# Last stage of a decoder block on one core: variance and centring on VectorE, a block turned in halves, clipped parts joined, two sums on other engines

## What was changed

The last tile's variance gets its factor and addend in one VectorE instruction, and GpSimd only raises it to the power; in that time VectorE centres the row and multiplies it by gamma, and one more instruction scales it and adds beta. The last block of `x3` is turned in two halves of 256 rows, the first ahead of the last tile, each into one bank; the banks of the last two units change places. For blocks 1 to 3 VectorE joins `over` and `under` into one tile, `min(x + low bound, over)`, so that TensorE has one correction matmul where it had two. Units 1 and 3 are scaled by ScalarE out of PSUM and added to `x` by GpSimd. The orders on TensorE and VectorE are changed to fit. The declarations of five semaphores are left out below.

```diff
@@ -1183,9 +1183,13 @@
     t_bank = [banks(psum, n) for n in (4, 5, 7)]
     y_bank = banks(psum, 6)
     v_bank = {4: banks(psum, 6), 5: banks(psum, 7), 6: banks(psum, 5)}
-    x_bank = [[banks(psum, n) for n in pair] for pair in ((0, 1), (2, 3), (4, 5), (6, 7))]
+    x_bank = [[banks(psum, n) for n in pair] for pair in ((0, 1), (2, 3), (4, 5))]
+    half_bank = [banks(psum, n).rearrange("p (c t) -> p c t", c=EC) for n in (7, 6)]
     UNITS = TILES // 2
-    out_bank = [banks(psum, u) for u in range(UNITS)]
+    out_bank = [banks(psum, u) for u in (0, 1, 2, 3, 4, 5, 7, 6)]
+    POOL_ADDS = (1, 3)
+    MERGED = (1, 2, 3)
+    scaled = zeros[:, 0:len(POOL_ADDS) * BLK].rearrange("p (n t) -> p n t", n=len(POOL_ADDS))
     top_row, top_all = banks(psum, 5)[0:1, 0:P], banks(psum, 5)[:, P:P + 1]
 
     mask_loaded, rows_loaded = keep["mask_loaded"], keep["rows_loaded"]
...
@@ -1253,7 +1262,10 @@
 
             out = io["out"].rearrange("(u t p) e -> u p t e", p=P, t=2)
             for u in range(UNITS):
-                sp.wait_ge(out_added, u + 1)
+                if u in POOL_ADDS:
+                    sp.wait_ge(pool_added, POOL_ADDS.index(u) + 1)
+                else:
+                    sp.wait_ge(out_added, u + 1 - len([v for v in POOL_ADDS if v < u]))
                 sp.dma_start(out[u], x[:, 2 * u:2 * u + 2, :]).then_inc(out_sent, 16)
             sp.wait_ge(out_sent, 16 * UNITS)
 
@@ -1306,12 +1318,20 @@
                     lower_query(i + 2, h)
                 if not first:
                     finish(i - 1)
-                measure(i)
+                if not last:
+                    measure(i)
 
             pool.wait_ge(rows_loaded, 32)
             for h in range(2):
                 fill(h, h)
             pairs(pool, body)
+
+            pool.wait_ge(var_ready, 1)
+            nc.gpsimd.tensor_tensor(scale[:, :], vb[:, :], consts[:, 2:3], ALU.pow).then_inc(pool_step, 1)
+            for n, u in enumerate(POOL_ADDS):
+                rows = x[:, 2 * u:2 * u + 2, :].rearrange("p t e -> p (t e)")
+                pool.wait_ge(out_scaled, n + 1)
+                nc.gpsimd.tensor_tensor(rows, rows, scaled[:, n, :], ALU.add).then_inc(pool_added, 1)
 
         @block.vector
         def _(dve):
@@ -1348,14 +1368,30 @@
                 nc.vector.tensor_tensor(x3_low[tb][:, c, :], x3_t[:, tb, c, :], x3_high[:, tb, c, :].bitcast(F32),
                                         ALU.subtract).then_inc(x3_rest, 1)
 
+            def rest_of_half(n):
+                tb, cols = NB - 1, slice(n * 2 * P, (n + 1) * 2 * P)
+                dve.wait_ge(x3_cut, tb * EC + n + 1)
+                dve.wait_ge(x3_copied, tb * EC + n + 1)
+                nc.vector.tensor_tensor(x3_low[tb][:, :, cols], x3_t[:, tb, :, cols],
+                                        x3_high[:, tb, :, cols].bitcast(F32), ALU.subtract).then_inc(x3_rest, 1)
+
+            def centre_last_rows():
+                i = TILES - 1
+                dve.wait_ge(mv_done, i + 1)
+                nc.vector.tensor_scalar(vb[:, :], mv[:, 1:2], 1.0 + FFN_LN_EPS, LN_EPS * FFN_LN_EPS,
+                                        ALU.mult, ALU.add).then_inc(var_ready, 1)
+                dve.wait_ge(zg_done, i)
+                nc.vector.scalar_tensor_tensor(out=z[:, :], in0=x[:, i, :], scalar=mv[:, 0:1], in1=gamma[:, :],
+                                               op0=ALU.subtract, op1=ALU.mult).then_inc(centred, 1)
+
             def last_rows():
                 i = TILES - 1
-                dve.wait_ge(z_done, i + 1)
+                dve.wait_ge(pool_step, i * POOL_STEPS + 1)
+                dve.wait_ge(centred, 1)
                 dve.sem_inc(waits_met, 1)
-                nc.vector.tensor_tensor(z[:, :], z[:, :], gamma[:, :], ALU.mult).then_inc(last_row, 1)
+                nc.vector.scalar_tensor_tensor(out=x3[:, i, :], in0=z[:, :], scalar=scale[:, :], in1=beta[:, :],
+                                               op0=ALU.mult, op1=ALU.add).then_inc(last_row, 1)
                 dve.wait_ge(last_row, 1)
-                nc.vector.tensor_tensor(x3[:, i, :], z[:, :], beta[:, :], ALU.add).then_inc(last_row, 1)
-                dve.wait_ge(last_row, 2)
                 nc.vector.tensor_reduce(abs_max[:, i:i + 1], x3[:, i, :], axis=AX_X, op=ALU.max,
                                         apply_absolute_value=True).then_inc(abs_done, 1)
                 dve.wait_ge(abs_done, TILES)
@@ -1365,6 +1401,13 @@
                 dve.wait_ge(x3_copied, tb * EC + EC)
                 nc.vector.tensor_scalar(under[:, tb, :, :], x3_t[:, tb, :, :], bound[:, 0:1], 0.0,
                                         ALU.add, ALU.min).then_inc(under_done, 1)
+
+            def whole_excess(tb):
+                dve.wait_ge(x3_copied, tb * EC + EC)
+                dve.wait_ge(over_done, tb + 1)
+                nc.vector.scalar_tensor_tensor(out=under[:, tb, :, :], in0=x3_t[:, tb, :, :], scalar=bound[:, 0:1],
+                                               in1=over[:, tb, :, :], op0=ALU.add,
+                                               op1=ALU.min).then_inc(excess_done, 1)
 
             def add_out(u):
                 dve.wait_ge(out_ready, u + 1)
@@ -1420,27 +1463,28 @@
                                         v_parts[0:rows, tiles[0]:tiles[0] + m, 0, :].bitcast(F32),
                                         ALU.subtract).then_inc(v_low, 1)
             pairs(dve, body)
-            for c in range(EC):
-                rest_of_rows(2, c)
+            centre_last_rows()
             largest(TILES - 2)
-            scale_row(TILES - 1)
             last_rows()
+            rest_of_rows(2, 0)
             dve.wait_ge(top_turned, 1)
             nc.vector.tensor_reduce(top_1[:, :], top_row, axis=AX_X, op=ALU.max).then_inc(top_found, 1)
-            rest_of_rows(NB - 1, 0)
+            rest_of_rows(2, 1)
             dve.wait_ge(top_everywhere, 1)
             for n in range(2):
                 nc.vector.tensor_scalar(bound[:, n:n + 1], top_all, (1 - 2 * n) * (QB - FFN_EPS) / QB, None,
                                         ALU.mult).then_inc(bound_done, 1)
-            rest_of_rows(NB - 1, 1)
+            rest_of_half(0)
             dve.wait_ge(bound_done, 2)
             lower_bound(0)
-            lower_bound(1)
-            for tb in range(NB):
-                for u in range(2):
-                    add_out(2 * tb + u)
-                if tb + 2 < NB:
-                    lower_bound(tb + 2)
+            rest_of_half(1)
+            whole_excess(1)
+            add_out(0)
+            whole_excess(2)
+            whole_excess(3)
+            for u in range(1, UNITS):
+                if u not in POOL_ADDS:
+                    add_out(u)
 
         @block.scalar
         def _(act):
@@ -1478,16 +1522,25 @@
                                      ACT.Copy).then_inc(v_high, 1)
             exponential(0, 0)
             pairs(act, body)
-            for tb in range(NB):
+            for tb in range(NB - 1):
                 for c in range(EC):
                     act.wait_ge(x3_turned, tb * EC + c + 1)
                     nc.scalar.activation(x3_high[:, tb, c, :], x_bank[tb][c], ACT.Copy).then_inc(x3_cut, 1)
                     nc.scalar.activation(x3_t[:, tb, c, :], x_bank[tb][c], ACT.Copy).then_inc(x3_copied, 1)
+            for n in range(2):
+                tb, cols = NB - 1, slice(n * 2 * P, (n + 1) * 2 * P)
+                act.wait_ge(x3_turned, tb * EC + n + 1)
+                nc.scalar.activation(x3_high[:, tb, :, cols], half_bank[n], ACT.Copy).then_inc(x3_cut, 1)
+                nc.scalar.activation(x3_t[:, tb, :, cols], half_bank[n], ACT.Copy).then_inc(x3_copied, 1)
             act.wait_ge(bound_done, 2)
             act.wait_ge(x3_copied, NB * EC)
             for tb in range(NB):
                 nc.scalar.activation(over[:, tb, :, :], x3_t[:, tb, :, :], ACT.Relu,
                                      bias=bound[:, 1:2]).then_inc(over_done, 1)
+            for n, u in enumerate(POOL_ADDS):
+                act.wait_ge(out_ready, u + 1)
+                nc.scalar.activation(scaled[:, n, :], out_bank[u], ACT.Copy,
+                                     scale=keep["beta"][:, :]).then_inc(out_scaled, 1)
 
         @block.tensor
         def _(pe):
@@ -1506,19 +1559,28 @@
                 if part == 1:
                     last.then_inc(e_ready, 1)
 
+            def turn_half(n):
+                pe.wait_ge(xn3_done, min(NB * TPB - 2 + 2 * n, TILES - 1))
+                for k in range(2 * n, 2 * n + 2):
+                    for c in range(EC):
+                        last_x = nc.tensor.transpose(half_bank[n][:, c, k % 2 * P:(k % 2 + 1) * P],
+                                                     x3[:, (NB - 1) * TPB + k, c * P:(c + 1) * P], ident[:, :])
+                last_x.then_inc(x3_turned, 1)
+
             def turn_rows(tb):
-                pe.wait_ge(xn3_done, min((tb + 1) * TPB, TILES - 1))
+                pe.wait_ge(xn3_done, (tb + 1) * TPB)
```

(48 more changed lines are left out.)

## What the kernel has to compute

```python
x = x + attn(_layernorm(x), ...)            # 16 heads, a mask by pages of 64
x = x + xattn(_layernorm(x), ctx, mask, ...)  # 1601 keys, one head of 1024
x = x + ffn(_layernorm(x), weight, ln_gamma, ln_beta)

def ffn(x, weight, ln_gamma, ln_beta):      # LN_EPS = 0.001, EPS = 1e-05, QB = 128.0
    mu, var = mean(x), var(x)               # of each row
    xn = (x - mu) * rsqrt(var + LN_EPS) * ln_gamma + ln_beta
    beta = mean(abs(weight))
    w_q = clip(round(weight / (beta + EPS)), -1.0, 1.0)
    gamma = max(abs(xn))                    # over all tokens and features
    xq = clip(xn * QB / gamma, -QB + EPS, QB - EPS)
    return (xq @ w_q) * (gamma * beta / QB)
```

## The kernel as it stood

| what | us |
|---|---|
| median time of three runs | 806.59 |
| span of the profiled execution | 803.3 |
| TensorE busy | 745.3 (93%) |
| VectorE busy | 619.4 (77%) |
| ScalarE busy | 427.0 (53%) |
| GpSimd busy | 150.2 (19%) |
| mean and variance of the last tile are there (start of L1412, its length) | 783.09, 0.18 |
| GpSimd's three steps on the variance of the last tile (L1270, L1272, L1274) | 0.59, 0.52, 0.55 |
| the last tile's row is ready (start of L1357, its length) | 786.23, 0.43 |
| the largest value of each partition is known (start of L1362, its length) | 787.14, 0.17 |
| both bounds are known (start of L1433, length of both) | 789.22, 0.22 |
| TensorE on the last weighing and the corrections | 789.49 to 799.83 |
| first and last write of the result are issued | 794.3, 800.6 |

### Its profile

One profiled execution on the slowest core, in us unless ns is written; L12 is line 12 of the kernel. 1 busy time (PEld: TensorE's weight loads), 2 busy tenths in 40 slices (PEclk: granted clock), 3 DMA queues, 4 the chain that ended last, 5 costly groups with the idle time before them and its releaser, 6 DMA issues. The chain is left out here.

```text
span 803.3 us, 12189 instructions
## 1 busy us (share of the span) xinstructions
PE 745.3 (93%) x4329; PEld 397.5 (49%) x4329; DVE 619.4 (77%) x1107; ACT 427.0 (53%) x879; POOL 150.2 (19%) x171
## 2 busy tenths in 40 slices
PE   8874797999999999999999997989999999999997
PEld 5431232333223333223333332258767999999986
DVE  4899687888998889999888863036754788888886
ACT  1552363676567776656777775951233333333353
POOL 2564000000000000000000000002314455555520
PEclk9986698899999999999999998999999999999999
DMA  7797331020000000000090000030001222222103
GB/s 207 197 284 214 65 106 40 2 67 27 27 2 1 1 2 1 1 1 1 5 301 1 1 1 2 1 112 4 1 1 42 83 82 82 82 82 82 41 1 105
DMA packets 27152, 47.32 MB, mean 59 GB/s; under 512 B 6112, under 2 KB 23008, under 8 KB 26336
## 3 DMA queue, kind: packets, MB, share of 16 engines
q1 hardware_dynamic: 25184, 43.94, 18.3%
q10 hardware_dynamic: 1920, 2.75, 1.2%
HBM read 38.16 MB, written 8.39 MB: 58 GB/s over the span
## 5 line engine op out<-in xcount | busy, mean ns | idle before, releaser
L496 DVE TENSOR_REDUCE part_max<-psum 128x1 f32<-128x512 f32 (+3 forms) x560 | 341.5, 669 | 54.8 <-PE psum L682 49.7
L601 ACT ACTIVATE probs<-psum 128x512 f32<-128x512 f32 (+3 forms) x640 | 293.7, 540 | 155.2 <-PE psum L707 154.2
L682 PE MATMUL psum<-k_stack,q_stack 96*128 96x512 bf16 (+4 forms) x640 | 214.8, 364 | 18.6 <-DVE psum L482 11.3
L707 PE MATMUL psum<-q_stack,k_stack 98*128 98x512 bf16 (+4 forms) x640 | 202.3, 357 | 13.2 <-DMA q_stack<-shift 11.5
L719 PE MATMUL psum<-probs,v_all 128*17 128x512 f32 (+3 forms) x1280 | 149.3, 539 | 0.3
L682 PEld LDWEIGHTS psum<-k_stack,q_stack 96*128 96x128 bf16 (+1 forms) x640 | 60.1, 99 | 171.6 <-DVE part_max L496 121.1
L707 PEld LDWEIGHTS psum<-q_stack,k_stack 98*128 98x128 bf16 (+1 forms) x640 | 60.9, 99 | 94.4 <-ACT probs L601 39.2
L890 POOL MEMSET eps<- 128x4 f32 x1 | 0.1, 102 | 459.2 <-POOLq L283 459.2
L1503 PE MATMUL psum<-ctx_part,qc_part 128*128 128x402 f32 x384 | 77.2, 350 | 1.8 <-PEq L875 1.8
L1579 PE MATMUL psum<-v_parts,p_part 128*128 128x512 f32 (+3 forms) x416 | 77.3, 342 | 0.0
L1503 PEld LDWEIGHTS psum<-ctx_part,qc_part 128*128 128x128 f32 x384 | 69.6, 189 | 3.3 <-issue 2.6
(11 more groups left out here) (146 smaller groups left out, 681.0 us busy)
## 6 DMA issues: line engine op xcount, KB each, us to landing
mask<-in_mask SPq DMA_DIRECT2D x16, 800.5 KB, 4.4
pieces<-k_stack SPq DMA_DIRECT2D x24, 256.0 KB, 4.7
q_stack<-pieces SPq DMA_DIRECT2D x24, 256.0 KB, 4.2
k_stack<-pieces SPq DMA_DIRECT2D x24, 256.0 KB, 4.5
x_sb<-in_x SPq DMA_DIRECT2D x4, 512.0 KB, 8.9
out<-x_sb SPq DMA_DIRECT2D x8, 256.0 KB, 2.2
q_stack<-in_ctxT SPq DMA_DIRECT2D x1, 1601.0 KB, 11.0
probs<-in_cos ACTq DMA_DIRECT2D x4, 256.0 KB
```

The source lines that it names most:

```text
L496: nc.vector.tensor_reduce(part_max[:, h:h + m, r, c:c + 1], src, axis=AX_X, op=ALU.max).then_inc(m_read, 1)
L601: nc.scalar.activation(probs[:, s % 2, h, col:BLK], s_bank[h][:, col:BLK], ACT.Exp, scale=ATTN_SCALE).then_inc(exp_done, 1)
L682: last = nc.tensor.matmul(out, q_stack[b][0:rows, g * G + h, r * P:(r + 1) * P], k_stack[c][0:rows, g * G + h, 0:keys], start=True, stop=True)
L707: nc.tensor.matmul(s_bank[h][:, col:BLK], k_stack[s // TPB][0:rows, g * G + h, (s % TPB) * P:(s % TPB + 1) * P], q_stack[b][0:rows, g * G ...
```

## Forecast, written ahead of the run

Bound in turn by the maximum's chain, TensorE and the writes; afterwards writes done at 800.8 us plus 0.5 us give a span of 801.3 against 803.3, so 2.0 us off 806.59: 804.5 us, range 803.5 to 805.9.

## Timing with the edit

New time over old: 0.9977, so close to no change.

The changed kernel takes 804.05 us (median of 22 runs), the kernel before 806.36 us (also 22 runs). The ratio is 0.9977 with a 95% interval of 0.9967 to 0.9987: 1.9 us faster (0.0023 x 806.36), by the interval 1.0 to 2.7 us; the two medians lie 2.3 us apart. Forecast were 804.5 us and 2.0 us.

A forecast was written before the change was run, and what follows sets the result against it.

The forecast's parts named there:

- I had estimated 1.8 us for it: Way to the maximum: two GpSimd steps and one VectorE pass leave it, half the last block turned ahead; 1.8 us with handovers.
- Joining removes 2.6 us of TensorE, so that it ends about 4 us earlier: TensorE's end: joined clipped parts remove 24 of 64 correction matmuls, 2.6 us; with the shorter maximum chain, end near 795.7 us.
- VectorE and the writes don't follow: Kernel end: VectorE and the writes don't gain as much as TensorE's about 4 us; span about 801.3 us against 803.3.
- VectorE's end, forecast 2.6 us earlier: VectorE's last sum ends about 798.0 us instead of 800.6; joined passes add 1.6 us, moved sums take away 1.5 us.
- Almost without a gap: VectorE from the maximum on: claimed to work almost without a gap, ending its last sum about 798.0 us.
- Five writes behind unit 3 end the kernel: In-order writes: unit 3 ready about 796.1 us, five 256 KB writes of 0.77 us behind it, done at 800.8 us.
- The strongest way to the other side: GpSimd's two sums: VectorE slows them threefold, holding up all later writes; time 809.5 us; chance of slower 0.07.

## Looking back

### Why the prediction held, and which of its steps missed

The forecast was 2.0 us off the time; measured are 1.9 us (ratio 0.9977, 0.9967 to 0.9987), 1.45 us of them seen in the profiles of the tail, which is the time from the start of the last tile's variance to the end of the span (20.21 us before, 18.76 us changed). The rest is within the interval and isn't explained by anything in the traces. For the tail the forecast came to 18.2 us (801.3 less 783.09), so that 2.0 lies so near to 1.9 is in part luck.

**Main cause: the last tile's row, and with it the maximum and the bounds, is known earlier.** The maximum starts 1.73 us sooner after the last variance (2.32 us against 4.05). With the three GpSimd steps and the three VectorE passes put back, the tail was 1.08 us longer (19.84 us against 18.76); with the remainders of block 2 also back between variance and row, where they slow GpSimd's steps from 0.19 to 0.58 and 0.52 us, it was 1.71 us longer (20.47 us) and the kernel took 1.0011 (1.0001 to 1.0022) of the time of the one before. With these two kept and the clipped parts separate and all sums on VectorE it took 0.9971 (0.9958 to 0.9983). So this piece is both needed and, with the new order and the halves, enough. Those 1.71 us are the 1.73 us by which that row was ready later (3.56 us after the variance against 1.83): what the row gains comes through whole. With parts separate and sums on VectorE, TensorE worked from the last row's transposes to its end with no gap over 0.1 us, so there it was the row that let it end earlier, not the bounds. I had estimated 1.8 us for it. The GpSimd step that is left took 0.72 us instead of 0.55; why was not tested.

**"Joining removes 2.6 us of TensorE, so that it ends about 4 us earlier": right, but the joining was worth nothing at the end.** TensorE ended 3.9 us earlier (12.8 us after the variance against 16.7). Without joined parts and moved sums it ended 15.2 us after the variance: 1.5 us came with the earlier row and 2.4 us with the joining. Yet the tail without them took 18.60 us against 18.76 with both. The prediction said that VectorE and the writes don't follow; it did not say that the earlier row alone would bring all there is to bring, and left readers to think that the two gains met a common limit.

**VectorE's end, forecast 2.6 us earlier, came 2.5 us earlier** (15.03 us after the variance against 17.51), but by another sum. A joined pass took 1.28 us for the 1.27 worked out (the two lengths used, 0.75 and 0.48 us, give 1.29). The third took 2.30 us, as GpSimd's first sum ran when it started; with no sum on GpSimd all three took 1.28. I had looked for this contention only in the other direction, GpSimd slowed by VectorE. "Almost without a gap" missed a wait too: the first joined pass stood 0.47 us for ScalarE's part. What made up for both is that VectorE's passes overlap at their ends. Its sums of 512 columns follow each other every 0.66 us, less than their 0.74 to 0.75 us of length; from the maximum to the last sum the lengths and the wait add up to 13.9 us in a stretch of 12.7 us. The forecast went by lengths. That these misses, 1.5 us one way and 1.2 us the other, nearly cancelled was luck.

**"Five writes behind unit 3 end the kernel": right in kind, wrong in the unit.** The forecast's 3.9 us (five times 0.77) count unit 3's own write; four stand behind it. Unit 3 was ready 12.93 us after the variance (forecast 13.0, as 796.1 less 783.09). But unit 2's sum stands on VectorE behind two joined passes, one of them the stalled one, and came only at 12.40 us, so the gapless stream had six writes: data from 798.7 to 803.3 us, 4.6 us at 340 GB/s. The last write landed after 3.2 us instead of 2.2, and the span ended 3.7 us behind the last sum instead of 2.7. The last byte stood 0.8 us before the end where I had set 0.5. So the stream began 0.5 us earlier than forecast (13.3 us after the variance against 13.8), was one write of 0.77 us longer and stood 0.3 us further from the end: together the tail was 0.55 us longer than forecast. With only half of each write sent, it took 17.15 us, 1.6 us less, while VectorE's last sum stood at 15.03 us in both: the writes set the last part of the time.

**The strongest way to the other side, that VectorE slows GpSimd's two sums threefold and with them all later writes, did not come.** They took 1.64 and 1.27 us, not three times 1.41 us.

Left open: what turning the last block in halves is worth by itself. With the old row and order but halves, joined parts and moved sums in place, the tail took 0.26 us more than before (20.47 against 20.21), so these three together don't pay; they weren't separated further. Between the maximum and the bounds 0.58 us were saved (1.50 us against 2.08), and 1.50 to 1.54 us stood there in every variant of the changed kernel; by the program that is due to the halves and to remainders that no longer wait there for ScalarE, which wasn't tested alone.

### What to carry to other kernels

Where a value over all rows gates the rest, shorten the way from the last row to it, and keep VectorE's long passes with two inputs out of the time in which GpSimd does small steps for it. Taking work off the engine that ends last pays only until the next one; draw up the end of each engine and of the writes before choosing, as here the 2.4 us of TensorE that the joining saved bought nothing. With writes sent in order, the unit that comes late decides how many run back to back at the end, so sums may belong ahead of work for later units; that order was not tested here.

### What the runs showed of the hardware that was not expected

- VectorE and GpSimd hold each other up, in both directions. A VectorE pass over two tensors in SBUF took 2.30 us instead of 1.28 beside a GpSimd addition that itself took 1.64 us instead of 1.27; the VectorE pass already running when that addition began kept its 1.28 us. GpSimd additions of one column took 0.58 and 0.52 us instead of 0.19 beside VectorE subtractions. VectorE's sums with one operand in PSUM kept 0.74 to 0.75 us while GpSimd's second addition ran in its 1.27 us. With the clipped parts separate, GpSimd's first addition began beside a VectorE pass with one tensor input (1024 columns, 0.75 us) and took 1.47 us. The Trainium skill, "GPSIMD Engine Reference", section "Key points", says that GpSimd shares its SBUF interfaces with VectorE and that they contend where the VectorE instruction has two SBUF inputs or is in a mode with two ports. The passes of 2.30 and 0.69 us here have two SBUF inputs, and these traces agree.
- Back to back, the writes moved 332 to 352 GB/s in stretches of 1 us. The Trainium skill, "DMA: Bandwidth & Descriptors", section "Specifications", has about 358 GB/s as the limit of HBM for one core. These writes stay just below it, but it is no ceiling for all traffic of this kernel: in the same trace the four stretches of 1 us from 416 to 420 us moved 394 to 416 GB/s.
- Executions of the same work differ by 2 us, and the difference arises early. The last variance started at 782.4 to 783.8 us in the five profiles with a mean granted clock of 0.961 or 0.962, at 784.3 to 785.6 us in the three with 0.957 or 0.958. ScalarE's first pass over attention scores started at 89.1 to 89.9 us in the five and at 90.8 to 91.7 us in the three. What causes it was not tested. A difference between two spans of this size must be read from a common mark onwards.
